# Global attention: value matmuls in two halves of 256 columns, and the selection of results one item apart

**Profiler page.** How to read it: one execution, slowest core, us unless ns; L and a number is a source line. 1 busy time by engine, 2 the same in 40 slices (tenths; PEclk the granted TensorE clock), 3 DMA queues, 4 the chain that set the end, 5 groups by cost and what they waited for, 6 DMA issues and landing times.

```text
span 653.1 us, 14782 instructions
## 1 busy us (share of the span) xinstructions
PE 594.9 (91%) x5571; PEld 362.7 (56%) x5571; DVE 515.4 (79%) x919; ACT 364.2 (56%) x582; POOL 308.8 (47%) x254
## 2 busy tenths in 40 slices
PE   8777987999999999999999889888999989998994
PEld 7455665766766676667667566543232324454442
DVE  5887888889889798898898966877778776575883
ACT  0233453477566575674775563413765577634882
POOL 4664464556455646464665742513210010261886
PEclk8998999999999999999999999998999999998998
DMA  8413010010010101010101144151975336215441
GB/s 257 105 33 107 18 35 9 18 33 10 21 32 18 27 17 27 17 26 19 34 10 28 24 112 99 45 105 54 241 183 159 109 96 219 67 36 127 62 48 11
DMA packets 33298, 44.04 MB, mean 67 GB/s; under 512 B 9248, under 2 KB 24652, under 8 KB 32460
## 3 DMA queue, kind: packets, MB, share of 16 engines
q1 hardware_dynamic: 26172, 40.97, 23.9%
q0 software_dynamic: 3968, 2.12, 2.5%
q10 hardware_dynamic: 3088, 0.01, 0.3%
HBM read 27.54 MB, written 8.41 MB: 55 GB/s over the span
## 4 chain that ended last, share of the span: by engine, by line
PE 64%; DVE 15%; ACT 7%; issue 7%; POOL 4%; DMA 1%; POOLq 0%; DVEq 0%; SPq 0%; ACTq 0%
PE ps L1652 6%; PE ps L1683 4%; PE ps L1605 4%; PE ps L1553 3%; PE ps L1890 3%; PE ps L1661 3%; PE ps L1538 3%; PE ps L1580 3%; PE ps L1624 3%; PE ps L1788 3%; PE ps L1539 3%; PE ps L1613 3%; PE ps L1590 3%; PE ps L1544 3%; PE ps L1772 3%
## 5 line engine op out<-in xcount | busy, mean ns | idle before, releaser
L693 POOL TENSOR_TENSOR rnorm<-ssum_c,neg_half 128x16 f32<-128x16 f32 x32 | 94.7, 2960 | 102.1 <-DVE ssum_c L1099 100.7
L1328 DVE TENSOR_REDUCE mneg<-ps 128x2 f32<-128x1024 f32 x64 | 77.5, 1220 | 20.8 <-PE ps L1772 19.8
L701 POOL TENSOR_TENSOR region_r<-region_b,region_w 128x512 f32<-128x512 f32 x60 | 77.7, 1316 | 33.9 <-DVE region_b L1104 33.0
L929 ACT ACTIVATE region_r<-ps 128x1024 f32<-128x1024 f32 x64 | 63.3, 1024 | 32.3 <-PE ps L1788 32.0
L822 ACT ACTIVATE region_w<-ps 128x1024 f32<-128x1024 f32 x32 | 32.8, 1025 | 59.9 <-PE ps L1539 57.1
L658 POOL TENSOR_TENSOR var_eps<-mv,eps 128x4 f32<-128x4 f32 x20 | 11.3, 563 | 95.7 <-DVE mv L1041 95.1
L785 POOL DMA_INDIRECT out<-region_r x24 | 38.3, 1596 | 21.0 <-DVE region_r L1455 13.8
L798 ACT ACT_TABLE_LOAD x37 | 47.5, 1283 | 1.4 <-PEq L2037 0.7
L1652 PE MATMUL ps<-region_w 128*114 128x512 f32 x96 | 46.0, 603 | 1.2
L1126 DVE TENSOR_REDUCE smx<-ps 128x8 f32<-128x1024 f32 x32 | 38.9, 1217 | 9.4 <-PE ps L1580 9.4
L1605 PEld LDWEIGHTS ps<-region_b,pts 128*64 128x64 f32 x512 | 32.2, 137 | 24.5 <-issue 24.5
(11 more groups left out here) (291 smaller groups left out, 1455.0 us busy)
## 6 DMA issues: line engine op xcount, KB each, us to landing
region_w<-in_wx SPq DMA_DIRECT2D x16, 768.0 KB, 5.0
region_b<-region_w SPq DMA_DIRECT2D x56, 130.0 KB, 2.3
parts_dram<-region_b SPq DMA_DIRECT2D x6, 384.0 KB, 2.6
xs_dram<-region_w SPq DMA_DIRECT2D x1, 1548.0 KB, 7.3
region_w<-in_wqkv SPq DMA_DIRECT2D x2, 768.0 KB, 8.8
pts<-xs_dram SPq DMA_DIRECT2D x24, 64.0 KB, 2.1
region_w<-parts_dram SPq DMA_DIRECT2D x3, 384.0 KB, 6.6
region_b<-parts_dram SPq DMA_DIRECT2D x3, 384.0 KB, 7.5
```

Source lines behind the costliest of these rows:

```text
L693: g.tensor_tensor(rnorm[:, :], ssum_c[n % 2][:, :], neg_half[:, :], ALU.pow).then_inc(S["rnormed"], 1)
L701: g.tensor_tensor(dst, src, tab, ALU.mult).then_inc(S["rot_bb"], 1)
L929: act_(dst, bank(l1_bank[what, b, i], of=2), ACT.Exp).then_inc(T["ex"], 1)
L1328: d.tensor_reduce(mneg[b % 2][:, 2 * i:2 * i + 2], bank(l1_bank[what, b, i], of=2) .rearrange("p (q t) -> p q t", q=2), AX.X, ALU.max, neg ...
```

**Timings so far.**

| what | value |
|---|---|
| time, median of 3 | 655.63 us |
| profiled execution, its own time | 654.95 us |
| its span in the profile | 653.1 us |
| PE busy | 594.9 us (91%) |
| DVE busy | 515.4 us (79%) |
| ACT busy | 364.2 us (56%) |
| value matmuls (L1683), first and last start | 458.3 and 565.8 us |
| their records | 256, 589 to 617 ns each |
| ACT exponentials (L929) | 64, 1024 ns each |
| DVE maxima (L1328) | 64, 1220 ns each |
| starts of odd items' exponentials around the end of a sequence | 509.42, 512.68, 515.93, then 521.94 us |
| granted TensorE clock, 460 to 580 us | 1.00 |

**Task.**

```python
def _L1_attn_ref(x, Wq, bq, Wk, bk, Wv, bv, gamma, beta):
    H = 8
    B, S, D = x.shape
    dk = D // H
    ...
    v = (xn @ Wv + bv).reshape(B, S, H, D).transpose(0, 2, 1, 3)
    scores = jnp.einsum('bhsd,bhtd->bhst', q, k) / jnp.sqrt(jnp.asarray(dk, x.dtype))
    p = jax.nn.softmax(scores, axis=-1)
    att = jnp.einsum('bhst,bhtd->bhsd', p, v)
    out = att.reshape(S, B, D, H).sum(axis=-1).reshape(B, S, D)
    return out
```

**Change tried.** The value matmuls of a pair come as two halves of 256 query columns. The first half stands before the next odd item, the second before the even item after it; only the first half of the first pair sets `start`. At the start of a new sequence the last pair of the old one is multiplied whole at item 1, none at items 2 and 3, and the first pair of the new one whole at item 4. The copy of bank 7 becomes a step of its own ("copied"), ahead of the exponential of item 1 while maxima are left; the selection from the first bank ("sel") stands at item 1, that from the second ("end") at item 2. Once no maxima are left, values are whole again, behind the probs.

```diff
             for g in range(n):
+                m = g + LEAD
+                if g % 16 == 1 and g > 16 and m < n:
+                    yield "copied", g // 16 - 1, 0
                 yield "probs", g // 16, g % 16
-                m = g + LEAD
                 if m < n:
                     yield "max", m // 16, m % 16
                 if m % 16 == 0 and 16 < m <= n:
                     yield "shift", m // 16 - 1, 0
                 if g % 16 == 1 and g > 16:
+                    if m >= n:
+                        yield "copied", g // 16 - 1, 0
+                    yield "sel", g // 16 - 1, 0
+                if g % 16 == 2 and g > 16:
                     yield "end", g // 16 - 1, 0
...
-                if (what, i) == ("probs", 10) or what == "end":
-                    hg = int(what == "end")
+                if (what, i) == ("probs", 10) or what == "copied":
+                    hg = int(what == "copied")
                     a.wait_ge(T["pv"], 8 * b + 4 * (hg + 1))
...
-            def values1(b, i):
+            def values1(b, i, halves=(0, 1)):
...
-                for h in range(4):
-                    last = mm(ps[32 * h:32 * (h + 1), (6 + hg) * BANK:(7 + hg) * BANK],
-                              v1[b % 3][:, kt, 4 * hg + h, :], pt[i % 2][:, h, :], start=(kt == 0), stop=(kt == NT - 1),
-                              skip_group_check=True)
-                last.then_inc(T["pv"], 1)
+                for half in halves:
+                    cols = slice(half * SEQ // 2, (half + 1) * SEQ // 2)
+                    for h in range(4):
+                        last = mm(ps[32 * h:32 * (h + 1), (6 + hg) * BANK:(7 + hg) * BANK][:, cols],
+                                  v1[b % 3][:, kt, 4 * hg + h, :], pt[i % 2][:, h, cols], start=(kt == 0 and half == 0),
+                                  stop=(kt == NT - 1), skip_group_check=True)
+                if 1 in halves:
+                    last.then_inc(T["pv"], 1)
+
+            def values1_ahead(g):
+
+                b, i = divmod(g, 16)
+                pair, halves = (g // 2 - 1, (0,)) if i % 2 else (g // 2 - 2, (1,))
+                if b and i in (1, 4):
+                    halves = (0, 1)
+                if pair >= 0 and not (b and i in (2, 3)):
+                    values1(*divmod(pair, 8), halves)
...
                     first = 16 * b + i + LEAD < 16 * BATCH
-                    if first and i % 2 == 1 and (b or i > 1):
-                        values1(*divmod(8 * b + i // 2 - 1, 8))
+                    if first or 16 * b + i + LEAD == 16 * BATCH:
+                        values1_ahead(16 * b + i)
...
-                if what == "end":
-                    if b == BATCH - 1:
-                        values1(b, 7)
-                    for hg in range(2):
-                        pe.wait_ge(T["at_sb"], 2 * b + hg + 1)
...
-                    last.then_inc(T["sel_mm"], 1)
+                if (what, b) == ("copied", BATCH - 1):
+                    values1(b, 7)
+                if what in ("sel", "end"):
+                    hg = int(what == "end")
+                    pe.wait_ge(T["at_sb"], 2 * b + hg + 1)
...
+                    if hg:
+                        last.then_inc(T["sel_mm"], 1)
```

More of the change, by code:

```diff
@@ L311, in l1_steps @@
             last = BATCH - 1
-            yield from (("s_up", 0, 0), ("end", last, 0), ("silu", 0, 0), ("rstat", last, 0), ("scatter", 1, 0), ("scatter", 2, 0),
+            yield from (("s_up", 0, 0), ("copied", last, 0), ("sel", last, 0), ("end", last, 0), ("silu", 0, 0), ("rstat", last, 0), ("scatter", 1, 0), ("scatter", 2, 0),
                         ("gate", 0, 0), ("s_up", 0, 1), ("silu", 0, 1), ("gate", 0, 1), ("s_up", 1, 0), ("silu", 1, 0),
@@ L1806, in l1 @@
                     last.then_inc(M["logits"], 1)
-                if what == "end":
-                    if b == BATCH - 1:
-                        values1(b, 7)
-                    for hg in range(2):
-                        pe.wait_ge(T["at_sb"], 2 * b + hg + 1)
[L1812 to L1818, removed]
-                    last.then_inc(T["sel_mm"], 1)
+                if (what, b) == ("copied", BATCH - 1):
[3 more added lines that the diff above has]
+                    pe.wait_ge(T["at_sb"], 2 * b + hg + 1)
+                    cols = at_sb[hg].rearrange("p (l r) -> p l r", l=GRP)
+                    for l in range(GRP):
+                        for par in range(2):
+                            dst = ps[64 * par:64 * par + 64, (6 + hg) * BANK:(6 + hg) * BANK + 16 * (VG + 1)]\
+                                .rearrange("p (j l g) -> p j l g", j=2, l=GRP)[:, :, l, :]
+                            last = mm(dst, cols[:, l, :], sel[:, par, :].rearrange("p (j g) -> p j g", j=2),
+                                      start=True, stop=True)
+                    if hg:
+                        last.then_inc(T["sel_mm"], 1)
             keep_busy(4, 14)
```

**Predicted.** The prediction took a loop of waits through TensorE and ScalarE, not a full engine, as the bound. It counted 4 us from pairs and 3 us from sequence ends, 7 in all, giving 648.5 us, range 642 to 654.5.

**Effect.** New time over old: 0.9942, so faster.

The changed kernel takes 652.52 us (median of 9 runs, 648.92 to 653.94) against 656.60 (9 runs) for the kernel before: a ratio of 0.9942, 95% interval 0.9916 to 0.9968, so 4.1 us by the medians, or 0.6%, less. The profiled execution took 652.73 us, its span is 650.9 us.

A forecast was written before the change was run, and what follows sets the result against it.

The forecast's parts named there:

- The loop: Where maxima interleave with exponentials: a TensorE-ScalarE wait loop holds each pair at 3.25 us; halves cut it to 2.7.
- the number of pairs: Attention stretch with maxima: 0.2 us saved a pair over some 20 pairs, 4 to 5 us, counted as 4.
- the ends: Sequence ends: the 1.05 us copy runs beside TensorE, saving 1 to 1.5 us at two, partly a third: 3 us.
- the two terms: Halves in the pairs with maxima, 4 us, and the earlier copy with split selections at sequence ends, 3 us.

The follow-up runs named there:

- the halves alone: Changed kernel with the halves kept, but the bank 7 copy and both selections back in item 1 at a sequence end: 651.21 us, ratio 0.9942 to the kernel before.
- the new ends alone: Changed kernel with the new copy and selection order kept, but value blocks whole again before odd items: 652.77 us, ratio 0.9957 to the kernel before.

**Why the direction was right and the size nearly twice too large.**

**The main cause.** The changed kernel is 4.1 us faster (652.52 against 656.60 us, ratio 0.9942, 0.9916 to 0.9968), because the halves take the exponential off the chain of the regular stretch, where a pair of items goes from 3.25 to 3.08 us. It is not more, because TensorE then runs without a pause, and dividing the value block makes its own work dearer by 0.26 us a pair: two halves take 2 x 0.57 us where one block took 0.99, and the scores behind the second half 0.54 instead of 0.43. TensorE's own work with one block is 2.82 us a pair (0.99 of values, scores of 0.54 and three times 0.43), so it had stood waiting for 0.43, and only 0.17 was left as gain. With each half cut in two once more, every item took 0.25 us longer (1.79 against 1.54), 6.2 us in all between two marks of the attention, and the kernel became slower than before (ratio 1.0044, 1.0009 to 1.0079).

**The loop, right.** The prediction said that a loop exponential, max, values, probs holds the pair, and that halves shorten it to about 2.7 us until TensorE's own work of 3.0 to 3.1 takes over. It did: 3.08, and with whole blocks put back into the changed kernel the pair returned to 3.26 with the exponential on its chain.

**The first failed step, the number of pairs.** The prediction took 0.2 us over some 20 pairs and counted 4 us. A pair saved 0.17, close to that, but between the transposes for the second and the fourth sequence, 32 items, eight belong to the two sequence ends, where values come whole or not at all; 12 pairs are left, 2.0 us at most. With the copy and both selections put back into one item this stretch took 1.7 us less than before (57.41 against 59.12). Ahead of it, where VectorE's maxima and statistics and ScalarE's preparation of the next sequence lie on the chain, the whole stretch gave 0.7 us. In all the halves alone took 2.3 us off the attention, where 4 were counted.

**The second failed step, the ends.** The prediction took the copy of 1.05 us off the chain and counted 1 to 1.5 us at each of two ends and something at a third, 3 us in all. The copy left the chain, but the first selection, which had run while TensorE waited for that copy, came onto it: both now cost 2 x 1.06 us of TensorE, and before item 4 TensorE still pauses 0.33 us, for VectorE's division. An end went from 2.76 us above regular items to 2.24. With whole value blocks and the new ends alone the attention took 1.15 us less, 0.52 and 0.83 at the first two ends. At the third, past the maxima, nothing was gained (36.62 us against 36.43). The step that failed is that a wait was counted as gain without asking what ran in it.

**The sum.** 2.3 for the halves and 1.15 for the ends make 3.5; the trace of the whole change shows 3.64 us less in the attention, and the times show 4.1 with an interval of 2.1 to 5.5 (656.60 times 0.0032 and 0.0084). Forecast were 7. That 652.52 us lies within the stated range, 642 to 654.5, is owed to the width of the range: of 4 and 3 us the two terms gave 2.3 and 1.15.

**What is not settled.** By the times alone, the halves alone (651.21 us, ratio 0.9942) and the new ends alone (652.77, 0.9957) add to more than the whole; the intervals are some 3.4 us wide, and the split rests on the traces, one execution of each kernel. What in the change of shape costs the 0.25 to 0.26 us wasn't taken apart by a run of its own. Float32 before bfloat16 isn't enough for the scores' part: behind float32 matmuls with 128 output columns they took 0.43 us, behind the values' 32 columns 0.54. The rows show weight loads that begin only with their own block, with about 0.4 us idle before, on both sides of the values; the Trainium skill, "TensorEngine Tiling (Array Packing)", section "Key Properties", says that a changed tiling mode drains TensorE, which agrees, and gives no price for it.

**What to carry to other kernels.**

Cutting a long block on TensorE so that another engine gets its input sooner pays only as long as TensorE has pauses: add up its work of one period, with the price of each further entry into another matmul shape (here 0.25 to 0.26 us), and take that as the new period when it is longer than the shortened loop. When a wait is taken off the chain, look for what the waiting engine did in it; that work comes onto the chain in its place. Count a saving per period only over the periods that have the shape it was read from.

**What was not expected of the hardware.**

- Columns alone cost next to nothing here: eight records of 512 columns, sixteen of 256 and thirty-two of 128, back to back, took 0.99, 1.00 and 1.01 us. What costs is going back and forth between the shapes.
- The mean granted clock of TensorE differed from run to run of one kernel, 0.975 to 0.988, and with it the time by 4.6 us per 0.01; in the profiles it differed most in the first 100 us (0.97 in the first 50 us of the one before, 0.90 in the changed one) and less near the end (0.95 to 1.00 from 570 to 650 us), while from 150 to 400 us and from 460 to 570 us, the attention, all five show 1.00. That scatter is as large as the effect of this change, and the traces of the stretch itself were the better measure.
